# Moving the making and comparing of edge keys into the front stages of a graph network kernel, and the first scatters behind the attention pass

## What was changed

The arrays of the edge list and of the comparison are allocated ahead of `setup`, which fills their borders. The edge loads are issued by ScalarE in the first `edge_blocks`, ahead of the load of X. A class `EdgeKeys` has the key making, the comparisons and the addresses, in which each step that needs the result of the one before waits for it. `COMPARED` divides the comparisons: 1 to 6 behind the key making at the start of VectorE's part of `edge_blocks`, ahead of its wait for the list; 7 to 14 ahead of its wait for the located blocks; 15 to 18 ahead of its wait for the tile row; 19 to 21 and 22 to 24 in `att_weights`, where the sum of `bad` is now taken as well; three behind each of the first five blocks of `gat_rows`. Behind its last block come the addresses and the masks. `gat_rows` is written out without a loop. `HALO` is 40, so there are 39 comparisons in place of 47. In the attention pass SP clears the expert slots in groups 25 to 27, with a semaphore of their own, and POOL issues the scatters 0 to 40 behind its last gather, after a wait for the cleared count matrix. The finish stage issues 40 to 96, without masks; the later stages have 96 to 192, 192 to 216, 216 to 256, 256 to 600, and 600 to 832.

```diff
-HALO = 48
+HALO = 40
-COUNTS = (56, 152, 176, 216, 544)
+COMPARED = (6, 14, 18, 21, 24)
+COUNTS = (40, 96, 192, 216, 256, 600)
...
 def setup(g):
...
+            dve.memset(g.ends[0][:, :], PITCH - 1)
...
+            pool.iota(g.ends[1][:, :], [[1, EXT]], base=0, channel_multiplier=0)
...
 def edge_blocks(g, again=False):
...
+            for a, name in zip(g.ends, ("src", "dst")):
...
+                act.dma_start(a[0:P - 1, HALO:HALO + SC1], lines(0, P - 1)).then_inc(edges_in, 16)
...
             act.dma_start(g.X[:, 0:NT - 1, :], x[0:(NT - 1) * P, :].rearrange("(t p) d -> p t d", p=P)).then_inc(x_in, 16)
...
                 dve.memset(pads[:, 1, :], 2 ** 20).then_inc(front, 1)
+                keys = EdgeKeys(g, keyed)
+                dve.wait_ge(edges_in, 192)
+                keys.made(dve)
+                keys.compared(dve, 0, COMPARED[0])
...
                 ins.then_inc(ge_ready, 1)
+                if not again:
+                    keys.compared(dve, COMPARED[0], COMPARED[1])
                 dve.wait_ge(located, 1)
...
+                if not again:
+                    keys.compared(dve, COMPARED[1], COMPARED[2])
                 dve.wait_ge(tile_row, 1)
...
 def att_weights(g):
...
+            dve.tensor_tensor(g.bad[0:1, :], g.bad[0:1, :], g.unsorted[:, :], ALU.add).then_inc(bad_ready, 1)
+            keys.compared(dve, COMPARED[2], COMPARED[3])
+            dve.wait_ge(bad_sum, 1)
+            dve.tensor_scalar(g.irregular[:, :], ps[0:1, 6, 0:1], 1.0, None, ALU.min)
+            dve.tensor_scalar(g.limit[:, :], ps[:, 6, 0:1], 1000.0, None, ALU.mult)
             dve.wait_ge(turned, 1)
...
+            keys.compared(dve, COMPARED[3], COMPARED[4])
             dve.wait_ge(product1, 1)
...
 def gat_rows(g, halves):
...
+        def keep(dve, rows, i):
+
+            per = -(-(HALO - 1 - COMPARED[4]) // (NG - 1))
+            first = COMPARED[4] + per * i
+            keys.compared(dve, min(first, HALO - 1), min(first + per, HALO - 1))
+            if i == NG - 1:
+                dve.wait_ge(numbered, 1)
+                keys.addressed(dve, spare, again, once)
...
 def gat_sum(g, halves, acc, top, own):
...
-                if n < 3:
+                if 25 <= n < 28:
...
-            sp.wait_ge(padded, 2)
-            for a, name in zip(ends, ("src", "dst")):
...
             groups(pool, body)
+            pool.wait_ge(zeroed, 16 * NT)
+            count_some(g, pool, 0, COUNTS[0])
...
-                    if sl == 12 and m == 2:
-                        keys()
-                    if 0 < m - 2 < HALO:
...
-                    if sl == 12 and m - 2 == HALO:
...
 def gat_finish(g, acc, top, own):
...
-            pool.wait_ge(placed, 1)
-            count_some(g, pool, 0, COUNTS[0])
+            count_some(g, pool, COUNTS[0], COUNTS[1])
...
+class EdgeKeys:
...
+    def compared(self, dve, first, end):
+
+        g, same = self.g, self.g.same
+        for k in range(first + 1, end + 1):
+            self.link(dve, dve.tensor_tensor(same[:, :], self.key[:, 0:HALO + SC1], self.key[:, k:HALO + SC1 + k], ALU.is_equal))
+            dve.tensor_tensor(self.ahead, self.ahead, same[:, HALO:HALO + SC1], ALU.add)
+            self.link(dve, dve.tensor_tensor(self.behind, self.behind, same[:, HALO - k:HALO - k + SC1], ALU.add))
```

More of the change, by code:

```diff
@@ L501, in __init__, with repeat @@
         nload = len(weights) + (bias is not None) + len(extra)
+        def repeat(engine, body, n):
+            if straight:
+                for i in range(n):
+                    body(i, i == 0)
+            else:
+                each(engine, body, n)
         def where(engine):
@@ L748, in gat_rows, with numbers @@
         out = s.enter_context(g.nc.sbuf_tensor("gr_out", [P, G, WROW], F32))
+        keyed, numbered = sems(g.nc, s, "gr", "keyed numbered")
+        spare, again, once = (s.enter_context(g.nc.sbuf_tensor(f"gr_{n}", [P, SC1], I32)) for n in ("spare", "again", "once"))
+        keys = EdgeKeys(g, keyed)
+        def numbers(pool):
+            pool.iota(spare[:, :], [[1, SC1]], base=NP, channel_multiplier=PITCH).then_inc(numbered, 1)
+        def keep(dve, rows, i):
[5 more added lines that the diff above has]
+                keys.addressed(dve, spare, again, once)
         def setup_dve(dve, w, ready):
@@ L759, in gat_rows @@
         NodeStage(g, "gr", s, KD, D + 2 * HEADS, [(0, KD, g.inp["L0_gnn_W"])], None, ln=1, finish=finish,
-                  setup_dve=setup_dve, store=Store((tiles_of(g.gtable), lambda u: out[:, u, :])))
+                  setup_dve=setup_dve, store=Store((tiles_of(g.gtable), lambda u: out[:, u, :])),
+                  keep=keep, beside=numbers, straight=True)
 def tile_registers(engine, g, name):
@@ L843, in gat_sum @@
         zero = sb("zero", [P, D])
-        edges_in, padded, keyed, bad_chain = sems(nc, s, "gs", "edges_in padded keyed bad_chain")
-        ends = [sb(f"ends{i}", [P, EXT], I32) for i in range(2)]
-        same = sb("same", [P, HALO + SC1], BF16)
-        key = g.place[:, :].bitcast(F32)
-        ahead, behind = (ends[1][:, :].bitcast(BF16)[:, k * SC1:(k + 1) * SC1] for k in range(2))
         ps = s.enter_context(nc.psum_tensor("gs_ps", [P, 6, 512], F32))
@@ L1228, in _ @@
         def _(pool):
-            pool.iota(spare[:, :], [[1, SC1]], base=NP, channel_multiplier=PITCH).then_inc(numbered, 1)
-            pool.wait_ge(placed, 1)
-            count_some(g, pool, 0, COUNTS[0])
-        @block.tensor
-        def _(pe):
-            nc.tensor.matmul(ps[:, 0, 0:1], g.ones[:, :], g.bad[:, :], start=True, stop=True).then_inc(summed, 1)
+            count_some(g, pool, COUNTS[0], COUNTS[1])
         @block.scalar
@@ L1282, in column, with __init__, link, made @@
     return v.rearrange("(k p) -> p k", p=P)
+class EdgeKeys:
+    def __init__(self, g, sem):
+        self.g, self.sem, self.n = g, sem, 0
+        self.key = g.place[:, :].bitcast(F32)
+        self.ahead, self.behind = (g.ends[1][:, :].bitcast(BF16)[:, k * SC1:(k + 1) * SC1] for k in range(2))
+    def link(self, dve, ins):
+        self.n += 1
+        ins.then_inc(self.sem, 1)
+        dve.wait_ge(self.sem, self.n)
+    def made(self, dve):
+        g, key, ends, same = self.g, self.key, self.g.ends, self.g.same
+        mine = slice(HALO, HALO + SC1)
+        go = lambda ins: self.link(dve, ins)
+        go(dve.memset(key[:, 0:1], 0.0))
+        go(dve.tensor_tensor(key[:, 1:EXT], ends[1][:, 1:EXT], ends[1][:, 0:EXT - 1], ALU.not_equal))
+        go(dve.tensor_tensor_scan(key, key, key, 0.0, ALU.add, ALU.max))
+        go(dve.scalar_tensor_tensor(key, key, float(PITCH), ends[0][:, :], ALU.mult, ALU.add))
+        go(dve.tensor_tensor(same[:, 0:SC1], ends[1][:, mine], ends[1][:, 2 * HALO:EXT], ALU.is_equal))
+        go(dve.tensor_reduce(g.bad[:, :], same[:, 0:SC1], AX.X, ALU.add))
+        go(dve.tensor_scalar(ends[1][:, :], ends[1][:, :], 13, None, ALU.logical_shift_left))
+        go(dve.tensor_tensor(ends[0][:, :], ends[0][:, :], ends[1][:, :], ALU.bitwise_or))
+        dve.memset(self.ahead, 0.0)
+        go(dve.memset(self.behind, 0.0))
+    def compared(self, dve, first, end):
[4 more added lines that the diff above has]
+            self.link(dve, dve.tensor_tensor(self.behind, self.behind, same[:, HALO - k:HALO - k + SC1], ALU.add))
+    def addressed(self, dve, spare, again, once):
+        g, place = self.g, self.g.ends[0][:, HALO:HALO + SC1]
+        go = lambda ins: self.link(dve, ins)
+        go(dve.tensor_scalar(g.same[:, 0:SC1], self.behind, 0.0, None, ALU.is_le))
+        go(dve.scalar_tensor_tensor(g.value[:, :], self.ahead, 1.0, g.same[:, 0:SC1], ALU.add, ALU.mult))
+        dve.tensor_scalar(again[:, :], g.value[:, :], g.limit[:, 0:1], -1.0, ALU.is_le, ALU.mult)
+        go(dve.tensor_scalar(once[:, :], g.value[:, :], g.limit[:, 0:1], -1.0, ALU.is_gt, ALU.mult))
+        dve.tensor_tensor(again[:, :], again[:, :], spare[:, :], ALU.bitwise_and)
+        go(dve.tensor_tensor(once[:, :], once[:, :], place, ALU.bitwise_and))
+        dve.tensor_tensor(g.place[:, 0:SC1], once[:, :], again[:, :], ALU.bitwise_or)
@@ L2776, in kernel_body @@
                     g.idx0, g.loc0 = alloc(s3, "idx0", [P, C], U32), alloc(s3, "loc0", [P, C], BF16)
-                    setup(g)
-                    edge_blocks(g)
-                    resort(g)
-                    edge_blocks(g, again=True)
                     halves = alloc(s3, "halves", [P, NT, 2 * HEADS])
-                    att_weights(g)
-                    gat_rows(g, halves)
+                    with ExitStack() as s4:
+                        g.ends = [alloc(s4, f"ends{i}", [P, EXT], I32) for i in range(2)]
+                        g.same = alloc(s4, "same", [P, HALO + SC1], BF16)
+                        setup(g)
+                        edge_blocks(g)
+                        resort(g)
+                        edge_blocks(g, again=True)
+                        att_weights(g)
+                        gat_rows(g, halves)
```

109 lines of the change are left out of this document (33 added, 76 removed).

## The computation

```python
edge_index = jnp.stack([src, dst])
x = x + attention(layernorm(x), edge_index)   # 4 heads; softmax over a node's incoming edges
x = x + moe_top2(layernorm(x))                # 8 experts, the best two of each node
x = x + graph_net(layernorm(x), edge_index)   # 3 layers: mean over a node's neighbours
x = x + moe_top1(layernorm(x))                # 8 experts with a capacity
```

## Baseline

| what | before |
|---|---|
| time of the kernel, median of 3 runs | 6032.4 us (6026.71 to 6033.19) |
| the profiled execution | 6027.57 us |
| its span in the trace | 6026.0 us |
| its mean granted TensorE clock | 0.797 of full speed |
| TensorE busy | 4242.6 us, 70% |
| VectorE busy | 2770.6 us, 46% |
| GpSimd busy | 2287.1 us, 38% |
| ScalarE busy | 1981.1 us, 33% |

### Profiler output for the unedited kernel

The page is one execution under the profiler, slowest core; times in us unless marked ns, Lnnn a source line. Parts: engine busy times, 40 slices in busy tenths (PEclk is TensorE's granted clock), DMA queues, the critical chain, the costliest instruction groups (busy, mean ns, idle before and its releaser), DMA issues. The chain is left out here.

```text
span 6026.0 us, 70000 instructions
## 1 busy us (share of the span) xinstructions
PE 4242.6 (70%) x18152; PEld 3136.8 (52%) x18152; DVE 2770.6 (46%) x7322; ACT 1981.1 (33%) x5006; POOL 2287.1 (38%) x2356
## 2 busy tenths in 40 slices
PE   4376776766632049972307999999999997629992
PEld 3244444444422038861105777677777886616651
DVE  2488888878886211114305777533332332610104
ACT  1244444444532013320004666433333332211112
POOL 0366666666647767767772000100010010030004
PEclk8657656666665559986758999999999998769996
DMA  2643434343320137752102333533335332121213
GB/s 86 199 123 109 114 107 114 111 112 109 86 63 0 56 113 210 211 172 80 31 0 72 102 101 99 182 101 101 100 111 169 96 98 70 46 85 56 74 44 92
DMA packets 618026, 603.74 MB, mean 100 GB/s; under 512 B 151544, under 2 KB 541081, under 8 KB 617651
## 3 DMA queue, kind: packets, MB, share of 16 engines
q1 hardware_dynamic: 501064, 333.49, 18.6%
q0 software_dynamic: 110320, 259.57, 14.7%
q10 hardware_dynamic: 6268, 6.40, 0.3%
HBM read 428.62 MB, written 171.37 MB: 100 GB/s over the span
## 5 line engine op out<-in xcount | busy, mean ns | idle before, releaser
L1932 PE MATMUL gl_ps<-hp,gl_wide 128*128 128x512 f32 x7203 | 1735.8, 398 | 300.1 <-ACT gl_wide L1991 293.0
L1932 PEld LDWEIGHTS gl_ps<-hp,gl_wide 128*128 128x128 f32 x7203 | 1345.9, 188 | 633.1 <-ACT gl_wide L1991 297.3
L1024 PE MATMUL gs_ps<-gs_rows,gs_ohf 128*128 128x260 f32 x1760 | 878.7, 626 | 394.2 <-DVE gs_rows L1177 352.7
L911 POOL DMA_INDIRECT gs_rows<-gtable,gs_idx x880 | 918.1, 1043 | 572.6 <-PE gs_ps L1024 294.4
L1991 ACT CAST gl_wide<-gl_adj 128x512 fp32r<-128x512 uint8 (+2 forms) x1274 | 757.4, 596 | 1075.7 <-PE gl_ps L1932 711.6
L1292 POOL DMA_INDIRECT adj<-value,place x832 | 856.1, 1029 | 310.3 <-issue 268.8
L1024 PEld LDWEIGHTS gs_ps<-gs_rows,gs_ohf 128*128 128x128 f32 x1760 | 447.0, 295 | 509.7 <-issue 436.6
L1991 DVE CAST gl_wide<-gl_adj 128x512 fp32r<-128x512 uint8 (+2 forms) x637 | 262.2, 412 | 721.6 <-PE gl_ps L1932 668.9
L1894 POOL DMA_DIRECT2D parts<-gl_parts x98 | 56.9, 581 | 1224.0 <-DVE gl_parts L2071 1213.4
L961 ACT ACTIVATE gs_rows<-gs_rows 128x64 f32<-128x64 f32 x1760 | 488.2, 338 | 0.0
L2037 DVE TENSOR_TENSOR gl_cs<-gl_cs,gl_adj 128x512 f32<-128x512 f32 (+2 forms) x624 | 411.8, 660 | 60.9 <-DMA gl_adj<-adj 5.1
(11 more groups left out here) (379 smaller groups left out, 5209.1 us busy)
## 6 DMA issues: line engine op xcount, KB each, us to landing
gl_adj<-adj SPq DMA_DIRECT2D x1617, 64.0 KB, 1.9
m_w<-in_L_ffn_W SPq DMA_DIRECT2D x114, 512.0 KB, 5.1
adj<-gs_zero SPq DMA_DIRECT2D x49, 784.0 KB, 4.4
parts<-gl_parts POOLq DMA_DIRECT2D x98, 384.0 KB, 3.0
hp<-parts POOLq DMA_DIRECT2D x14, 1792.0 KB, 10.1
gl_own<-parts POOLq DMA_DIRECT2D x147, 128.0 KB, 3.6
n_w<-in_L_ffn_w SPq DMA_DIRECT2D x16, 1024.0 KB, 11.8
slots<-gs_zero SPq DMA_DIRECT2D x3, 4864.0 KB, 19.1
```

The lines of the kernel that those rows point to most:

```text
L911: pool.indirect_dma_start(rows[:, z, k, :], None, g.gtable, bass.IndirectOffsetOnAxis(idx[:, z, k:k + 1], 0)).then_inc(landed[z], 16)
L1024: nc.tensor.matmul(ps[:, sl % U, 0:D + HEADS], ohf[:, (sl // U) % 2, sl % U, :], slot_row(z, sl)[:, 0:D + HEADS], start=True, stop=True).t ...
L1932: ins = nc.tensor.matmul(ps[:, bank(n, u), :], wide[:, (NT * n + j) % WR, u * P:(u + 1) * P], hp[:, j, :], start=j == 0, stop=j == NT - 1)
```

## On the chip

Faster: a run takes 2.5% less time than it did.

The changed kernel takes 5882.8 us (median of four runs, 5878.69 to 5885.49) where the kernel before takes 6032.8: a ratio of 0.9754, with a 95% interval of 0.9741 to 0.9766. The forecast was 5868, its range 5828 to 5912. The profiled execution took 5880.4 us against 6027.57 before; between the two spans (6026.0 and 5878.8) lie 147.2 us, where 159.7 were forecast. The 12.5 us of difference are what is left of misses on both sides; the table further down lists them.

What follows compares the result with a forecast made beforehand. VectorE was taken to pace attention, POOL's scatters the finish stage and layer_rows. Terms: 209.6 us gained, 49.9 lost, so 159.7 less than the profiled 6027.6, giving 5867.9; forecast 5868, range 5828 to 5912.

Steps and rivals of the forecast that it cites:

- 47 comparisons leave the pass: Attention pass: VectorE loses 47 comparisons, 100 us gained; rival that VectorE doesn't pace the pass, chance 0.04.
- key making, last step: Attention pass: the key making leaves, 9.4 us gained; the last step (addressed) leaves its one group, 1.6 gained.
- the pass's start, to the first running maximum: Attention's start: neg no longer queues behind twelve edge loads, gathers end VectorE's first wait; 25.0 us gained, ends 20 and 33.
- clears of the slots: Attention groups 25 to 27: moved expert-slot clears lose 3 us, ends 0 and 57; rival that they stall the pass, chance 0.08.
- 40 scatters behind the last gather: Attention's end: scatters take 53.6 us, just fitting POOL's idle 54.54, so 0; rival slow scatters, 28 us, chance 0.09.
- finish stage: Finish stage: POOL starts 5.2 us earlier, the early time holds four scatters; 5.2 us gained.
- moe0: moe0: 16 more scatters end inside VectorE's last copy, so 0; up to 20 us lost if that cover went.
- layer_rows: layer_rows: 56 scatters leave at 0.97 + 0.30 us each, with nothing else there after 2925; 71.4 us gained.
- edge stage and att_weights: Front: VectorE waits for edge loads (landing at 46), keys, six comparisons; 37.2 us lost; rival early landing, chance 0.12.
- setup: Setup: its memset and iota cost 0.8 us, ends 0 and 1.7.
- gat_rows: gat_rows: three linked comparisons (6.7 us) in five of seven blocks stick out of the cover; 11.9 us lost, ends 0 and 33.
- The comparisons under waits: Edge stage (eight and four) and att_weights (three and three): comparisons inside VectorE's waits are free; uncovered, 26.7 and 13.3 us.

Runs made afterwards that it cites:

- e4: Changed kernel plus 39 comparisons and their additions in the attention pass, on arrays nothing reads: 5965.1 us.
- e7: Changed kernel with count matrix cleared two tiles per group, 56 scatters between attention's gathers and 36 behind the last, 56 fewer in layer_rows: 5819.2 us.
- e1: Changed kernel with each edge list's load of 127 lines split into loads of 112 and 15 lines: 5844.7 us.
- e6: Changed kernel with the 15 comparisons in gat_rows (k = 25 to 39) left out of the computation: 5863.6 us.
- e8: Changed kernel with e1's split loads, e7's scatters, expert slots cleared in 19 pieces, comparisons redistributed in the edge stage and gat_rows: 5764.1 us.
- e9: e8 with 32 of 49 count-matrix clears moved to the front, slot clears in groups 19 to 37, 70 scatters between gathers from group 20: 5740.1 us.
- e3: Changed kernel with the expert slots cleared in 38 pieces of 384 KB (groups 8 to 45), not three of 4864 KB: 5865.6 us.
- e5: Changed kernel with four scatters fewer behind the attention pass's last gather and four more in moe0: 5872.7 us in one run.
- e2: Changed kernel with the six dst edge loads issued by SyncE and the six src loads by ScalarE, lines kept together: 5882.3 us in one run.

## Looking back

### Why the prediction held, term by term

| term | forecast, us | profiles before and after, us |
|---|---|---|
| 47 comparisons leave the pass | -100 | -101 |
| key making, last step | -9.4, -1.6 | -9.4, -1.7 |
| the pass's start, to the first running maximum | -25.0 | -31.0 |
| clears of the slots | +3 | +15 |
| 40 scatters behind the last gather | 0 | +4.4 |
| finish stage | -5.2 | -5.6 |
| moe0 | 0 | +5.3 (open) |
| layer_rows | -71.4 | -77.3 |
| edge stage and att_weights | +37.2 | +39.6 |
| setup | +0.8 | +0.9 |
| gat_rows | +11.9 | +13.6 |

Five terms cost more than forecast, by 26 us together, and others gained some 13 us more. That the sum came within 12.5 us of the spans' difference is in part luck: the misses offset each other.

The mechanism was right at its two largest places. VectorE paces the pass, and e4 shows it by itself: a comparison that nothing needs costs 2.1 to 2.3 us where 2.24 had been read from the groups with and without one. The scatters pace layer_rows: from the first to the last they take 72.7 us less. e7 takes another 56 out of the stage, and it is 69.8 us shorter. The other 4.6 us of the stage lie behind its last scatter, which the forecast left out. They are not chance: the gap to POOL's next instruction is 8.31 us in both profiles of before and 3.7 us in the changed kernel and e1 to e6. The drain of POOL's queue at the stage's end, an instruction of its own in the trace, takes 5.4 us there in before and 0.8 in the changed kernel. In e7, e8 and e9 the gap is 8.3, 8.3 and 7.6 us again; on what it depends stays open.

Three more terms were mis-sized or held only by their number.

*The clears.* "I take **3 lost**, near the cover" failed. The clears didn't hold up neg, the only wait that was considered, nor did they stall the pass for 19.1 us each. They slowed VectorE's register loads, 5 us in each of three groups, and e3 shows that small pieces don't. The kernel before had this too: in the 24 us ahead of its first running maximum, beside the first slots' clear, these loads took 1.03 us on average, and 0.49 in the changed kernel. With the clears gone from there the first scan and the first maximum lie 11.8 us apart instead of 14.6, so the start gained 3 us more than forecast. In the interval behind it, which had the key making, the same loads fell from 0.86 to 0.43 us, seven of them; that this interval is shorter by just the 9.4 us of the key making is therefore not fully explained. Another 3 us of the start came from first gathers that landed sooner, 1.9 us behind the last of their sixteen issues instead of 4.6. That can't be the slots' clears, the first of which was issued at 237.96, behind the landing at 222.67. The twelve edge loads are no longer beside these gathers; no run tests whether this is the cause.

*The scatters behind the last gather.* "They take 53.6 us and just fit" was right about the issues, which took 52.7. What was left out is that POOL isn't done with its last issue: 5.9 us of drain follow, and the stage's barrier waits for them. In the finish stage of before this drain had been there too, 4.6 us behind the last issue, but that stage ended with POOL anyway and so carried it along. e5 shows it: with four scatters less the gap is gone.

*The edge loads.* "I take 42, so landing at 46" was near, 45 and 49.5, by the row of the same twelve loads. The cause was left open then; e1 and e2 show it. The packets of 127 lines went nearly one by one, those of 112 and 15 lines up to 18 at once. The Trainium skill, page "DMA: Bandwidth & Descriptors", section "Why a DMA increments its semaphore by 16 and not by 1", gives 127 partitions one engine; by its rule 112 get sixteen and 15 get fifteen. The trace agrees: VectorE's wait ends at 14.2 us with 112 and 15 lines and at 49.5 with 127. That page's rate gave 29 us for the two lists, an estimate; the trace's packets of the two lists took 42 us from the first to the last. So the term came out by the row it was taken from, without its cause.

The comparisons under waits cost nothing, as forecast. In gat_rows the blocks' periods grew by 1.2 us once and by 2.8 four times, for 1.1 and 2.7. e6 shows that the comparisons did it: without them the period falls by 3.03 us, of which writing the blocks out had given back 0.23. One period more, behind a block without comparisons, was 1.25 us longer, which the sum left out.

The prediction says that the trace disagrees with an inference on the writing of descriptors. Its rows show that a scatter's issue takes 1.75 us beside VectorE's two-tensor instructions and 0.97 without. Whether the writing of descriptors was held up or POOL's reading of the addresses in `place`, no run separates.

### What to carry to other kernels

The idle share of the engine that paces a stage isn't room: work put into the stage was paid in full (2.1 to 2.3 us each in e4), while the same work in a real wait elsewhere was free. Look at the outer dimension of every load that something waits for: 127 rows took 45 us, 112 and 15 took 10. Where a stage ends in indirect DMAs, count the drain behind the last issue. Where an engine waits for others by turns, as POOL does in the pass, single DMAs between its own can be free: e7's 56 cost nothing.

### What the runs showed of the hardware that wasn't expected

Loads of registers on VectorE became slower by a factor of 2.3 to 2.7 (0.36 to between 0.81 and 0.94 us) while a clear of 4.9 MB kept the DMA share at 0.72 to 0.79; clears of 784 KB, one per group, did no harm that shows, and two per group cost 0.76 us. Where a stage's last instructions are scatters, POOL's drain ended 4.6 to 5.9 us behind the last of them in the pass and the finish stage, and 2.5 us (changed kernel) and 7.1 us (before) behind it at the end of layer_rows, where POOL waits for their landing first. A loop of seven blocks written out ran 0.23 us per block faster than the loop.
